# A decoder layer on 8 cores: the first sequence's convolution moved from VectorE to TensorE, and the order of the opening stage changed

### Which function is being tuned?

```python
# x, ctx: (32, 128, 128).  Three post-layernorm blocks; the change lies in the first.
xn  = clip(norm_scale * x * rsqrt(mean(x*x, -1) + eps))
xc  = depthwise_causal_conv(xn, conv_w, K=4) + conv_b        # per channel, over tokens
xc  = xc * sigmoid(xc)
dt_raw, v, gate_raw = split(xc @ in_proj_w, 3)
dt  = clip(softplus(dt_raw + dt_bias), 0.001, 2.0); gate = sigmoid(gate_raw)
v_in = rope(v) * dt
L   = clip(cumsum(-dt, in chunks of 32), -20, 0)
... # decayed running sum of v_in inside a chunk, carries from chunk to chunk -> final
x   = layernorm(x + x + (head_mix(final) * gate) @ out_proj_w)
# then: 16-head attention of x on ctx that keeps the top 32 of 128 scores, + layernorm,
#       quantised feed-forward (128 -> 512 -> 128), + layernorm
```

### What does the change do?

The first sequence's convolution becomes four matmuls with the diagonals, plus one with a diagonal of the bias against ones; ScalarE and VectorE read the result from PSUM. GpSimd makes the taps first, then the other helpers, and the marks and the head-mix matrix directly after them instead of at 13 to 16 us. In the list, the product of the attention weights (`wqc`) now stands behind the projection of dt, and the dummy matmuls are 3, 9, 3, 9, 3 in place of 22, 1, 4, 4. GpSimd gets three waits for VectorE's results: before the rope's sum, before `vin`, and before `xs` of the second sequence. The gate's weights move from the in_proj load (now 3 blocks, not 4) to the "late" load; the early part of the attention weights is 2 blocks, not 3. From `first_scores.0` on the list is the same.

```diff
-WARM = (17, 22, 1, 4, 4,)
+WARM = (17, 3, 9, 3, 9, 3,)
...
-W_EARLY = 3 * D
+W_EARLY = 2 * D
...
-    warm.0 squares.0 setup_keys.0 rms.0 setup.0 xs.0 xs_turn.0 ctx_turn.0 warm.1 xn.0 ctxT_copy.0 conv.0 project_kv.0
-    warm.2 setup_idents.0 conv_exp.0 conv_cap.0 x_turn.0 conv_sigmoid.0 wqc.0 warm.3 k_copy_low.0 silu.0 project_dt.0
-    wqc_copy.0 project_values.0 dt_exp.0 kw.0 xT_copy.0 dt_cap.0 bias.0 softplus.0 rope.0 squares.1 cum.0 bias_copy.0
...
-    setup_mix.0 chunk_cum.0 decays.0 chunk_decay.0 state.0 chunk_exps.0 mk_copy.0 rms.1 raw_start.0 seed.0
-    gate_sigmoid.0 carry_cum.0 xs.1 carry.0 setup_marks.0 k_copy_high.0 mix.0 xs_turn.1 squares.2 gated.0 xn.1
...
+    warm.0 squares.0 setup_taps.0 rms.0 xs.0 xs_turn.0 ctx_turn.0 setup_idents.0 warm.1 xn.0 ctxT_copy.0 conv.0
+    setup_keys.0 setup.0 warm.2 conv_exp.0 conv_cap.0 conv_sigmoid.0 project_kv.0 setup_marks.0 setup_mix.0 x_turn.0
+    warm.3 k_copy_low.0 silu.0 project_dt.0 project_values.0 dt_exp.0 wqc.0 dt_cap.0 wqc_copy.0 softplus.0 kw.0
+    xT_copy.0 rope.0 cum.0 mixer_residual.0 rope_sum.0 kw_copy.0 bias.0 cap_cum.0 squares.1 project_gate.0 decay.0
+    mk.0 rms.1 chunk_cum.0 vin.0 chunk_decay.0 warm.4 decays.0 state.0 gate_exp.0 chunk_exps.0 mk_copy.0 gate_cap.0
+    seed.0 warm.5 gate_sigmoid.0 carry_cum.0 carry.0 bias_copy.0 k_copy_high.0 mix.0 xs.1 raw_start.0 gated.0
...
-        CONV_BANK = (None, ps_d, ps_b)
+        CONV_BANK = (ps_e, ps_d, ps_b)
...
             def xs(self, g):
                 w = part(MIXER_GROUPS[g])
                 self.e.wait_ge(*m[g].at("rms_ready"))
+                if g == 1:
+                    self.e.wait_ge(*m[0].at("fin_ready"))
...
                 c = cols(MIXER_GROUPS[g])
                 self.e.wait_ge(q["turned_ready"], 1)
+                self.e.wait_ge(*m[g].at("dt_ready"))
...
                 self.e.wait_ge(*m[g].at("dt_ready"))
+                if g == 0:
+                    self.e.wait_ge(*m[g].at("step_ready"))
                 ins = self.e.tensor_tensor(vin[:, c], vrot[:, c], dt_[:, c], ALU.mult)
...
+            def setup_taps(_):
+
+                g_.wait_ge(q["ident_made"], 1)
+                g_.wait_ge(q["early_loaded"], 16)
+                for j in range(K):
+                    marks["taps"] = st.done(g_.tensor_scalar(convdiag[:, j, :], ident, convw[:, j:j + 1], 0.0,
+                                                             ALU.mult, ALU.add))
+                marks["bias"] = st.done(g_.tensor_scalar(biasdiag[:, :], ident, convb, 0.0, ALU.mult, ALU.add))
...
-            def convolve_first(g):
-
-                chain, c = (z1, z2, z1, z), cols(MIXER_GROUPS[g])
-                v.wait_ge(*m[g].at("xn_ready"))
-                st.done(v.tensor_scalar(chain[0][:, c], xnp[:, 0, 0:S], convw[:, 0:1], convb, ALU.mult, ALU.add))
-                for j in range(1, K):
-                    st.wait()
-                    ins = v.scalar_tensor_tensor(chain[j][:, c], xnp[:, 0, j:j + S], convw[:, j:j + 1],
-                                                 chain[j - 1][:, c], ALU.mult, ALU.add)
-                    if j < K - 1:
-                        st.done(ins)
-                ins.then_inc(m[g].sem("conv_ready"), 1)
+            def silu_first(g):
+
+                c = cols(MIXER_GROUPS[g])
+                v.wait_ge(*m[g].at("sig_ready"))
+                v.tensor_tensor(xc[:, c], wide(CONV_BANK[g], MIXER_GROUPS[g]), zs[:, c], ALU.mult)\
+                    .then_inc(m[g].sem("xc_ready"), 1)
...
                 if g == 0:
-                    a.activation(ze[:, c], z[:, c], ACT.Exp, scale=-1.0).then_inc(m[g].sem("ze_ready"), 1)
+                    a.activation(ze[:, c], wide(CONV_BANK[g], which), ACT.Exp, scale=-1.0)\
+                        .then_inc(m[g].sem("ze_ready"), 1)
...
+                t.wait_ge(q["pool_steps"], marks["taps"])
+                t.wait_ge(q["masks_set"], 1)
+                t.wait_ge(*m[g].at("xn_ready"))
+                for j in range(K):
+                    ins = mm(wide(CONV_BANK[g], which).rearrange("p (b s) -> p b s", s=S), convdiag[:, j, :],
+                             xnp[:, part(which), j:j + S], start=(j == 0), stop=(j == K - 1 and g != 0))
+                if g == 0:
+                    t.wait_ge(q["pool_steps"], marks["bias"])
+                    ins = mm(wide(CONV_BANK[g], which), biasdiag[:, :], ones[:, :], start=False)
+                ins.then_inc(m[g].sem("conv_ready"), 1)
```

More of the change, by code:

```diff
@@ L54 @@
 BY_BITS = (1, 3, 5, 7, 8, 9, 10, 11, 12, 13, 14)
-WARM = (17, 22, 1, 4, 4,)
-TAIL_FROM = 5
+WARM = (17, 3, 9, 3, 9, 3,)
+TAIL_FROM = 6
 IDLE = (4, 4, 4, 4, 4, 3, 4, 4, 4, 4, 4, 4, 2, 4, 3, 3, 1, 1, 4, 4, 4,)
@@ L72 @@
 E_N = E_KM + KG
-I_DT, I_V, I_VSWAP, I_GATE = (D * j for j in range(4))
-C_COS, C_SIN, C_HD, C_HM, C_BO = 0, 128, 256, 264, 280
-C_N = C_BO + D
+I_DT, I_V, I_VSWAP = (D * j for j in range(3))
+C_COS, C_SIN, C_HD, C_HM, C_BO, C_GATE = 0, 128, 256, 264, 280, 408
+C_N = C_GATE + D
 K_COS, K_SIN, K_DTB, K_RUN, K_ENDS, K_PAST = (D * j for j in range(6))
@@ L80, with tables @@
 W_Q, W_K, W_OUT_T, W_OUT, W_V, W_O = (D * j for j in range(6))
-W_EARLY = 3 * D
-def tables(head_mix, out_bias):
+W_EARLY = 2 * D
+def tables(head_mix, out_bias, gate_w):
     c = np.zeros((P, C_N), np.float32)
@@ L88, in tables @@
     c[:, C_BO:C_BO + D] = out_bias[None, :]
+    c[:, C_GATE:C_GATE + D] = gate_w
     half = DH // 2
@@ L136 @@
-    setup_mix.0 chunk_cum.0 decays.0 chunk_decay.0 state.0 chunk_exps.0 mk_copy.0 rms.1 raw_start.0 seed.0
-    gate_sigmoid.0 carry_cum.0 xs.1 carry.0 setup_marks.0 k_copy_high.0 mix.0 xs_turn.1 squares.2 gated.0 xn.1
-    project_out.0 project_v.0 ctx_turn.1 mixer_sum.0 first_raw.0 clip_xn.1 conv.1 mixer_rstd.0 rms.2 first_scores.0
-    mixer_offset.0 idle.0 x1.0 xs.2 top.0 conv_exp.1 x1_turn.0 falls.0 xs_turn.2 x1T_copy.0 top.1 ctxT_copy.1
-    v_attn_copy.0 conv_cap.1 project_q.0 xn.2 project_kv.1 q_first.0 top.2 conv_sigmoid.1 scores.1 idle.1 top.3 silu.1
@@ L141 @@
[L141 to L180, removed]
@@ L181 @@
-    inverse.1 attn_residual.0 signs.17 normalise.1 scores.23 nonzeros.17 top.85 bar_rest.16 rank.17 exps.16 on_turn.0
-    top.75 barred.17 weigh.17 top.81 scores_copy.23 gaps.18 oT_copy.0 bar_rest.17 top.79 falls.18 turn_gaps.18 exps.17
-    top.82 idle.12 attn_out.0 gaps.19 signs.18 nonzeros.18 rank.18 highs.22 attn_sum.0 top.88 scores.24 barred.18
-    weigh.18 attn_mean.0 falls.19 attn_spread.0 top.92 turn_gaps.19 bar_rest.18 times_v.16 lows.22 top.93 signs.19
-    scores_copy.24 nonzeros.19 top.83 scores.25 exps.18 top.86 rank.19 attn_rstd.0 gaps.20 times_v.17 scores_copy.25
@@ L186 @@
-    barred.19 hidden_bias.0 attn_offset.0 top.89 falls.20 x2.0 turn_gaps.20 weigh.19 top.87 signs.20 bar_rest.19
-    times_v.18 top.90 clip_x2.0 nonzeros.20 rank.20 gaps.21 exps.19 x2_round.0 highs.24 falls.21 barred.20 top.94
-    scores.26 lows.24 turn_gaps.21 weigh.20 scores_copy.26 top.96 bar_rest.20 signs.21 scores.27 nonzeros.21 top.91
-    rank.21 exps.20 top.100 gaps.22 xq_turn.0 scores_copy.27 times_v.19 barred.21 top.101 falls.22 xqT_copy.0
+    warm.0 squares.0 setup_taps.0 rms.0 xs.0 xs_turn.0 ctx_turn.0 setup_idents.0 warm.1 xn.0 ctxT_copy.0 conv.0
@@ new lines @@
+    xs_turn.1 project_out.0 xn.1 project_v.0 ctx_turn.1 squares.2 mixer_sum.0 clip_xn.1 first_raw.0 conv.1
+    mixer_rstd.0 rms.2 ctxT_copy.1 first_scores.0 mixer_offset.0 idle.0 x1.0 xs.2 top.0 conv_exp.1 x1_turn.0 falls.0
+    xs_turn.2 x1T_copy.0 top.1 v_attn_copy.0 conv_cap.1 project_q.0 xn.2 project_kv.1 q_first.0 top.2 conv_sigmoid.1
+    scores.1 idle.1 top.3 silu.1 scores_copy.1 q_second.0 highs.1 gaps.0 project_dt.1 lows.1 k_copy_high.1
+    project_values.1 top.4 clip_xn.2 scores.2 dt_exp.1 top.5 turn_gaps.0 falls.1 v_copy.1 scores_copy.2 project_gate.1
@@ new lines @@
+    dt_cap.1 top.6 q_third.0 scores.3 rope.1 softplus.1 conv.2 signs.0 cum.1 scores_copy.3 gate_exp.1 nonzeros.0
+    cap_cum.1 highs.2 q_fourth.0 gate_cap.1 chunk_cum.1 scores.4 v_attn_copy.1 top.8 vin.1 conv_exp.2 mixer_residual.1
+    decay.1 rank.0 top.12 idle.2 scores_copy.4 chunk_decay.1 decays.1 idle.3 top.7 conv_cap.2 chunk_exps.1 barred.0
+    scores.5 state.1 conv_sigmoid.2 weigh.0 seed.1 gaps.1 bar_rest.0 carry_cum.1 top.9 scores_copy.5 carry.1
+    turn_gaps.1 gate_sigmoid.1 highs.4 signs.1 lows.4 lows.2 mix.1 exps.0 top.16 mx_copy.1 weigh.1 nonzeros.1 top.20
@@ new lines @@
+    rank.1 k_copy_low.1 scores.6 gated.1 top.10 centre.0 silu.2 project_out.1 top.13 mixer_sum.1 falls.2 project_dt.2
+    scores_copy.6 barred.1 mixer_mean.1 top.14 setup_wo.0 mixer_spread.1 scores.7 dt_exp.2 idle.4 mixer_rstd.1 top.11
+    ctx_turn.2 dt_cap.2 scores_copy.7 times_v.0 top.15 softplus.2 mixer_offset.1 gaps.2 top.17 x1.1 sum_dt.2
+    ctxT_copy.2 lows.6 turn_gaps.2 highs.6 x1_turn.1 idle.5 cum_copy.2 top.24 x1T_copy.1 signs.2 project_q.1 top.28
+    idle.6 nonzeros.2 cap_cum.2 q_first.1 bar_rest.1 rank.2 top.18 gaps.3 q_second.1 scores.8 exps.1 sum_chunks.2
@@ new lines @@
```

(71 more changed lines are left out.)

1 line of the change is left out of this document (removed).

### Where does the old version spend its time?

How to read it: one execution, slowest core, us unless ns; L and a number is a source line. 1 busy time by engine, 2 the same in 40 slices (tenths; PEclk the granted TensorE clock), 3 DMA queues, 4 the chain that set the end, 5 groups by cost and what they waited for, 6 DMA issues and landing times.

```text
span 124.6 us, 3438 instructions; the slowest of 8 cores (123.9 to 124.6 us)
## 1 busy us (share of the span) xinstructions
PE 115.5 (93%) x839; PEld 94.0 (75%) x839; DVE 109.4 (88%) x718; ACT 104.7 (84%) x362; POOL 91.1 (73%) x197
## 2 busy tenths in 40 slices
PE   6989799997999999999999999999999999999980
PEld 4677377794688777798788878877697988988670
DVE  5356769879999999999999999999999999999472
ACT  4357978999999999999988899699889899899631
POOL 5663865879799999998979998659888988751000
PEclk9999999999999999999999999999999999999999
DMA  3898000000000000000000000000000000010001
GB/s 73 139 277 274 2 8 5 0 0 0 0 5 3 0 0 0 3 0 8 0 0 3 0 8 0 3 0 5 3 0 0 0 0 8 3 42 0 0 5 42
DMA packets 2573, 2.86 MB, mean 23 GB/s; under 512 B 245, under 2 KB 2170, under 8 KB 2554
## 3 DMA queue, kind: packets, MB, share of 16 engines
q1 hardware_dynamic: 2410, 2.57, 7.9%
q10 hardware_dynamic: 144, 0.07, 0.2%
HBM read 2.38 MB, written 0.26 MB: 21 GB/s over the span
## 4 chain that ended last, share of the span: by engine, by line
PE 51%; DVE 19%; POOL 11%; ACT 7%; issue 7%; DMA 2%; POOLq 0%; ACTq 0%; DVEq 0%
PE ps_probsT L1702 11%; PE ps_ctx L1702 9%; PE ps_scores L1702 8%; PE ps_rank L1702 7%; DVE top L989 6%; PE ps_rank L1982 6%; DVE split L1005 5%; PE ps_b L1702 3%; PE ps_d L1702 3%; DMA vec<-in_early 2%; POOL gap L887 2%; POOL fall L897 2%; PE ps_e L1702 2%; PE ps_c L1702 1%; DVE rest L1005 1%
## 5 line engine op out<-in xcount | busy, mean ns | idle before, releaser
L989 DVE MAX8 top<-split 128x8 f32<-128x128 f32 (+1 forms) x180 | 37.3, 257 | 0.4 <-DVE split L1005 0.3
L1005 DVE MATCH_REPLACE8 split<-top,split 128x64 f32<-128x64 f32 (+1 forms) x120 | 28.2, 242 | 0.0
L887 POOL TENSOR_TENSOR gap<-sc_sb,top 128x256 f32<-128x256 f32 x31 | 19.0, 615 | 3.8 <-DVE top L989 3.4
L1702 PE MATMUL ps_scores<-kmaskT,qT 128*128 128x256 f32 x62 | 19.5, 396 | 0.7 <-ACT sc_sb L1225 0.3
L1702 PE MATMUL ps_probsT<-ident_sb,fall 128*128 128x128 f32 x124 | 19.8, 282 | 0.0
L897 POOL TENSOR_TENSOR fall<-sc_sb,top 128x256 f32<-128x256 f32 x31 | 18.9, 615 | 1.2 <-PE ps_probsT L1702 1.1
L1702 PEld LDWEIGHTS ps_probsT<-ident_sb,fall 128*128 128x128 f32 x124 | 16.8, 191 | 1.5 <-issue 0.7
L1702 PEld LDWEIGHTS ps_ctx<-vaug,prT 128*128 128x128 f32 x120 | 16.1, 191 | 0.7 <-ACT prT L1540 0.2
L1702 PE MATMUL ps_ctx<-vaug,prT 128*128 128x9 f32 x120 | 15.5, 239 | 0.0
L1982 PE MATMUL ps_rank<-ident_sb,gap 128*128 128x128 f32 x62 | 12.6, 285 | 1.1 <-ACT barredT L1523 0.2
L1518 ACT ACTIVATE nonzeroT<-signT 128x256 bf16<-128x256 bf16 x31 | 12.9, 416 | 0.8
(11 more groups left out here) (391 smaller groups left out, 297.9 us busy)
## 6 DMA issues: line engine op xcount, KB each, us to landing
w_sb<-in_w SPq DMA_DIRECT2D x2, 256.0 KB
wts<-in_weights SPq DMA_DIRECT2D x2, 192.0 KB, 5.3
tok<-in_by_token SPq DMA_DIRECT2D x1, 384.0 KB
win_sb<-in_in_proj_w SPq DMA_DIRECT2D x1, 256.0 KB, 5.0
cst<-in_late SPq DMA_DIRECT2D x1, 204.0 KB, 5.3
x_sb<-in_x SPq DMA_DIRECT2D x1, 192.0 KB, 5.7
ctx_sb<-in_ctx SPq DMA_DIRECT2D x1, 192.0 KB, 6.1
out<-out_sb SPq DMA_DIRECT2D x1, 128.0 KB, 1.8
```

The costliest lines, as they stand in the source:

```text
L887: g_.tensor_tensor(gap[:, u % MARKS, :, :], sc_sb[:, s, :, :], top[:, s, :, TOPK - 1:TOPK].broadcast_to([P, HG, S]), ALU.subtract)\
L989: ins = v.max(top[:, s, j, 8 * r:8 * r + 8], left(j))
L1005: ins = v.match_replace(after(j), top[:, s, j, 8 * r:8 * r + 8], left(j), TAKEN)
L1702: return t.matmul(out_, lhsT, rhs, start=start, stop=stop)
```

### What were the times without the change?

| | us |
|---|---|
| measured time, median of 3 (126.51 to 126.66) | 126.58 |
| profiled execution, its own time | 126.52 |
| its span, slowest core (all cores 123.9 to 124.6) | 124.6 |
| GpSimd: first step that needs the small vectors begins | 3.98 |
| GpSimd: taps, helper identities done (13 instructions), then idle 2.68 | 8.54 |
| GpSimd: head-mix matrix, 0.60 long, begins | 13.00 |
| GpSimd: marks (6 instructions) | 14.34 to 16.03 |
| first scores begin on VectorE (line 1084) | 17.14 |
| VectorE busy, 0 to 17 us | 8.98 |
| VectorE busy, 25 to 110 us (85 us) | 83.39 |

### Did it help?

The edit hardly moved the run time (-0.27%).

The changed kernel takes 126.19 us (median of 7 runs, 125.92 to 126.26); the kernel before took 126.58 beside it (7 runs, 126.43 to 126.66). The ratio is 0.9973, with a 95% interval of 0.9962 to 0.9983: faster, by 0.39 us, where 1.1 had been forecast.

The account below looks back on a forecast made before the run. One chain of short steps bounds the opening; behind it VectorE is busy 83.39 of 85 us. Savings of 0.6, 0.25, 0.15 and 0.1 make 1.1 us: 126.6 to about 125.5, 8 times in 10 between 124.7 and 126.3.

Parts of the forecast that it names:

- The convolution saves 0.1, the projection 0.5: Opening: convolution on TensorE ends near 7.3 us, not 7.37; projection of dt begins about 9.1, not 9.69; together 0.6 us saved.
- The waits keep GpSimd off VectorE's scan steps, so step_sum is 0.25 shorter: Before the chunk scan: step_sum, 0.56 us beside GpSimd's sum, falls to near 0.3 like similar steps, saving 0.25 us.
- Carries 0.15, by the scaling that no longer runs beside them: VectorE's carries: without the second sequence's scaling beside them they save perhaps 0.15 us.
- GpSimd comes free near 11.1, just when the rope's sum is wanted; up to 0.3 lost: GpSimd in the opening: bias diagonal, marks and head mix use up its idle 2.68 us, perhaps costing 0.3 of the gain.
- The way to the other side: Slowed GpSimd brings vin a microsecond or more after the scan's other input, first scores later: 127.1 us; slower given 0.07.
- The gate and mix 0.1: Gate and head mix, before the first scores: fewer obstacles save 0.1 us.
- What the opening saves shifts the rest by the same amount: Behind the first scores the list is unchanged, so the rest of the run moves earlier by the opening's whole saving.

### Why was the prediction right in its direction and wrong in its size?

- **Main cause.** The forecast was faster, 1.1 us, 125.5 in all; measured were 126.19 against 126.58. The kernel is faster because TensorE begins the first sequence's projection of dt 0.69 us earlier (9.34 to 8.65, median of 8 cores). Before, it began 0.70 us after its input, the gated result xc, was ready, since TensorE's queue had the product of the attention weights, four dummies and, on four cores, a wait of 0.25 to 0.44 us for GpSimd's identities ahead of it; now it begins 0.05 after. Behind the projection the changed kernel is slower: 7.44 us to the first scores before, 7.69 after. Of the 0.69, 0.47 was given back before the scan over the chunks, in the queues of ScalarE and GpSimd, and 0.23 came back from shorter carries (the steps that pass the state from chunk to chunk); 0.69 - 0.47 + 0.23 = 0.45, by which the first scores moved (16.79 to 16.34). The median core's span, over all runs, fell by 0.46 us and the slowest core's by 0.40, which is the measured 0.39. That the projection's place is the cause is read from the timelines and, by exclusion, from three runs in which the convolution, the waits or the marks alone were put back and the projection kept its early place; no run puts the weight product back by itself. The changed loads are no rival for it: the projection's weights had landed at 7.20 us in the kernel before and at 6.59 in the changed one (slowest cores).
- **"The convolution saves 0.1, the projection 0.5": right in sum, the convolution's part not to be told from zero.** Together they were to bring 0.6 and brought 0.69. With the convolution put back on VectorE and all else changed, the kernel took 126.31 us against 126.53 before (ratio 0.9977, the changed kernel 0.9973), and xc was ready 0.02 us later than in the changed kernel.
- **"The waits keep GpSimd off VectorE's scan steps, so step_sum is 0.25 shorter": the step that failed, together with ScalarE's queue, which the forecast put at nothing.** The instruction did shrink, from 0.56 us on every core to 0.29 on four and 0.44 on four. But the forecast took an instruction's saving for the chain's. From the beginning of the projection to that of the scan the median core went from 3.28 to 3.75 us, and the 0.47 more lie in three places:
  - 0.28 up to dt's logarithm. 0.10 of it comes before dt's exponential begins (the projection's two passes took 0.49 instead of 0.39), and 0.18 behind the copy of the weight product, which the new list puts ahead of the logarithm on ScalarE.
  - 0.14 up to step_sum. GpSimd's backlog fell beside VectorE's steps there: the running sum of dt took up to 0.54 us instead of 0.42, its clipping up to 0.43 instead of 0.30.
  - 0.05 up to the scan, although step_sum was shorter. On four cores `shrink`, the decay that ScalarE makes from step_sum, stood behind the second sequence's square root: on the slowest core step_sum ended at 12.05 and `shrink` began at 12.57, 0.52 us later, where it had been 0.09 in the kernel before. On the other four cores the scan waited for `vin`, GpSimd's product of the rotated values and dt.

  Two runs weigh the two queues. With the marks and the head-mix matrix late, so that GpSimd was free when dt was ready, the distance was still 3.70 us: ScalarE's queue and the longer passes give back 0.42 without GpSimd. With ScalarE's copy, squares and root behind the chain it was 3.52, and GpSimd's `vin` was last on every core. Against a gain of 0.25 stands a loss of 0.47, 0.72 us in all, beside a miss of 0.71; the other terms cancel to within 0.1. The forecast had also named the wrong neighbour: in the kernel before, GpSimd's sum ended at 11.79, step_sum began at 11.91, and it was `vin` (11.87 to 12.33) that ran beside it.
- **The waits.** Without GpSimd's three waits the kernel took 126.01 us against 126.55 (ratio 0.9964, interval 0.9952 to 0.9976; the changed kernel 0.9962 to 0.9983): they earn nothing that shows. step_sum took 0.44 us in the median and nothing waited for it, as ScalarE was not ready to use it on any core; from the projection to the first scores it was 7.70 us against 7.69.
- **"Carries 0.15, by the scaling that no longer runs beside them": the size about right, the neighbour right, the wait not needed for it.** They went from 0.81 to 0.58 us. In the kernel before, the step beside the second sequence's scaling took 0.39 us and the one beside the first mark 0.33, instead of 0.25. Without the wait they took 0.60, since the scaling comes earlier in the new order and is over by their second step.
- **"GpSimd comes free near 11.1, just when the rope's sum is wanted; up to 0.3 lost": the time right, the loss nearly nothing.** It came free at 10.64 to 11.34, and on four cores its `vin` ended last before the scan, 0.17 to 0.33 us after the decays were ready. Of this only 0.04 or 0.05 us reached the first scores, and 0.20 on one core. The way to the other side, `vin` a microsecond or more behind the scan's other input and 127.1 us, did not come near. With the marks and the head-mix matrix back in their late place it was free in time on every core, and the first scores came 7.67 us after the projection instead of 7.69; the kernel took 126.85 us, because the marks then held up the second sequence. The forecast did not see that early marks, with the scaling made to wait, are worth 0.66 us behind the first scores and nearly none in front of them.
- **"The gate and mix 0.1": nothing.** From the end of the carries to the gated product the median core took 0.58 us in both, and from there to the first scores 1.90 us before and 1.88 after.
- **"What the opening saves shifts the rest by the same amount": right.** The median core took 107.4 us from its first scores to its end before and 107.3 after.
- **Two other orders did not bring the rest of the gain.** With ScalarE's copy, squares and root moved behind the chain the scan came at 12.10 instead of 12.40, but the carries then waited for the gate's exponential, the first scores came at 16.62, and the kernel took 127.27 us. With the gate's projection moved forward as well, the gated product came 0.45 us earlier (14.46 to 14.01) and the time was 126.26 us: all of it was lost again between that product and the first scores (2.40 us instead of 1.88), where the output projection waited behind the second sequence. In the 7.15 us between the start of dt's exponential and the first scores, ScalarE is busy for 5.97 and TensorE for 6.78 on the slowest core, 1.47 of them with dummies, so what was put behind one wait landed in front of another. Whether another place for the squares and the root, with the second sequence's turn behind the output projection, would free the 0.45 us stays open.

### What carries over to other kernels?

When a change reorders queues, work out the new chain on every engine in its new order, and above all ask what now stands ahead of the instruction that is to profit: a step that ends earlier is worth nothing if the engine that uses its result is busy until later. An instruction made shorter is a gain only if its end was waited for; check the start of its consumer, not its own length. In a stage where two engines carry two sequences' work, compare the distance between the first and the last milestone of the stage core by core (here 7.44 us before, 7.67 to 7.87 after): it spreads less than the start times, 1 us apart, and the step in the middle that improves tells little.
